# Taking one ScalarE square root behind two copies: the order of ScalarE's work in the third stage of a four-layer graph network

## The edit

In every step of `loop_e` but the last, ScalarE issues `s2_first(q + 1)` (two semaphore waits and one root of 128 x 7 elements) after the copy and the square of z1(q) and ahead of the squares of `p1_first`, instead of ahead of the wait for z1(q). The other engines' programs are the same.

```diff
                 A(YS[:, span(q), :], pYt, ACT.Copy).then_inc(s2["xTc"].sem, 1)
                 if more:
                     p1_second(q + (3 * EG + 1), i + (3 * EG // 2 + u), 1 - u)
-                if more:
-                    s2_first(q + 1)
                 wait(act, s2["z1"], s2["z1"].done(q))
                 hold(act)
                 if more:
                     A(Z[:, span(q), :], pZt, ACT.Copy, accum_out=col(S1, q)).then_inc(s2["zc"].sem, 1)
                     A(scratch(6), pZt, ACT.Square, accum_out=col(S2, q)).then_inc(s2["sq"].sem, 1)
+                    s2_first(q + 1)
                     p1_first(q + (3 * EG + 2), u)
```

## The computation

```python
x = layernorm(x + L0(x, src, dst, ...))
x = layernorm(x + L1(x, src, dst, ...))        # relu((D_dst^-1/2 * segment_sum(...)) @ W + b)
# inside L2, on edges:
h = concatenate([x[src], edge_attr], axis=1)
h = elu(batchnorm_train(h @ W1 + b1, g1, be1))  # statistics over all 12,500 edges
sums = segment_sum(h, dst)
...
x = layernorm(x + L2(...)); x = layernorm(x + L3(...))
```

## The kernel as it stood

| | before |
|---|---|
| time, median of 3 (range) | 1791.06 us (1790.11 to 1793.6) |
| profiled execution, its time | 1793.6 us |
| its span | 1791.2 us |
| TensorE busy | 1192.6 us, 67% |
| VectorE busy | 1210.5 us, 68% |
| ScalarE busy | 1065.3 us, 59% |
| GpSimd busy | 1000.2 us, 56% |
| stage of the change, first root of `s2_first` to last | 671.0 to 843.1 us, 14 roots |

### Its profile

One profiled execution on the slowest core, in us unless ns is written; L12 is line 12 of the kernel. 1 busy time (PEld: TensorE's weight loads), 2 busy tenths in 40 slices (PEclk: granted clock), 3 DMA queues, 4 the chain that ended last, 5 costly groups with the idle time before them and its releaser, 6 DMA issues. The chain is left out here.

```text
span 1791.2 us, 31884 instructions
## 1 busy us (share of the span) xinstructions
PE 1192.6 (67%) x6930; PEld 940.7 (53%) x6930; DVE 1210.5 (68%) x4359; ACT 1065.3 (59%) x4475; POOL 1000.2 (56%) x915
## 2 busy tenths in 40 slices
PE   2877565688377747777677756777978687885420
PEld 1544454577366635544566644556855565654420
DVE  6565465677288838887698862325569899997750
ACT  0332344688288835555677742227868688888960
POOL 4674577100466535553755416761168799984775
PEclk9897568799688968888787768888999899997655
DMA  3111445465355544444455546551269555554321
GB/s 108 52 46 30 133 138 147 119 175 155 95 139 160 159 124 138 129 132 131 124 162 165 175 136 196 173 156 62 72 215 339 170 176 170 169 175 130 96 74 38
DMA packets 267233, 245.58 MB, mean 137 GB/s; under 512 B 21170, under 2 KB 229950, under 8 KB 267186
## 3 DMA queue, kind: packets, MB, share of 16 engines
q1 hardware_dynamic: 245106, 207.24, 38.0%
q0 software_dynamic: 22080, 37.82, 7.8%
HBM read 145.88 MB, written 100.37 MB: 137 GB/s over the span
## 5 line engine op out<-in xcount | busy, mean ns | idle before, releaser
L604 POOL DMA_INDIRECT GS<-sums,IX x294 | 290.1, 987 | 117.4 <-issue 84.9
L604 POOL DMA_INDIRECT GS<-in_x,IX x196 | 199.5, 1018 | 75.9 <-issue 53.1
L1063 ACT ACTIVATE WK<-WK 128x128 f32<-128x128 f32 x490 | 143.9, 295 | 38.3 <-issue 18.6
L680 POOL TENSOR_SCALAR WK<-WK,bn2c 128x896 f32<-128x896 f32 x58 | 146.2, 2521 | 7.4 <-ACT WK L1399 7.3
L672 POOL TENSOR_TENSOR GS<-WK,pn 128x896 f32<-128x896 f32 x56 | 130.3, 2326 | 32.4 <-DVE WK L1915 30.3
L708 POOL DMA_INDIRECT out<-YS,OUTI x98 | 102.5, 1045 | 49.1 <-issue 28.3
L1063 ACT ACTIVATE WK<-pX 128x128 f32<-128x128 f32 x350 | 91.1, 291 | 64.3 <-DVE XM L1620 40.5
L634 POOL DMA_INDIRECT sums<-LR,REPI x4 | 4.1, 1024 | 222.9 <-issue 140.6
L785 PE MATMUL acc<-XM 128*128 128x129 f32 x392 | 64.7, 330 | 85.6 <-DVE XM L1620 85.3
L779 PEld LDWEIGHTS pX<-wM,WK 128*128 128x128 f32 x700 | 104.4, 235 | 22.7 <-issue 22.7
L779 PE MATMUL pX<-wM,WK 128*128 128x128 f32 x700 | 116.0, 331 | 0.0
(11 more groups left out here) (357 smaller groups left out, 3948.1 us busy)
## 6 DMA issues: line engine op xcount, KB each, us to landing
WK<-x_dram SPq DMA_DIRECT2D x60, 448.0 KB, 3.9
WK<-in_xT SPq DMA_DIRECT2D x58, 448.0 KB, 4.7
out<-GS SPq DMA_DIRECT2D x56, 448.0 KB, 3.2
sums<-PT SPq DMA_DIRECT2D x42, 448.0 KB, 3.0
x_dram<-XM SPq DMA_DIRECT2D x32, 448.0 KB, 4.7
x_dram<-WK SPq DMA_DIRECT2D x28, 448.0 KB
WK<-sums SPq DMA_DIRECT2D x28, 448.0 KB
sums<-PT SPq DMA_DIRECT2D x14, 462.0 KB, 4.0
```

Source lines behind the costliest of these rows:

```text
L604: pool.indirect_dma_start(GS[:, u, k, 0:width], None, rows_of, bass.IndirectOffsetOnAxis(ap=IX[:, u, k:k + 1], axis=0)).then_inc(gathered[ ...
L680: pool.tensor_scalar(scratch(2 + u), scratch(6 + u), bn2c[:, 1:2], None, ALU.add).then_inc(p2["xb"].sem, 1)
L1063: last = A(junk[:, k, 0:D], src_t[:, k, :], ACT.Square, accum_out=ss[:, k:k + 1])
```

## Timing with the edit

Run time went up by 0.91%.

The changed kernel takes 1802.99 us (median of 6, 1797.65 to 1810.38) against 1789.76 us (6 runs, 1788.28 to 1793.6) for the kernel before measured beside it: 13.2 us slower. The ratio is 1.0091, with an interval of 1.0065 to 1.0117; it takes in all 23 executions of the changed kernel on record (median 1806.79 us), and by it the loss is some 16 us. The profiled execution took 1803.62 us, its span is 1801.6 us.

A forecast was written before the change was run, and what follows sets the result against it. The prediction took a ring over VectorE, TensorE and ScalarE to bound each step. Step growth of 4 to 5 us plus 1.4 us in the last step gave 6 us, hence 1797 us, range 1793 to 1801.5.

The forecast's parts named there:

- What bounds a step: Stage step: a loop of waits over VectorE, TensorE and ScalarE sets its time; the moved root is not on it.
- The growth of one step: Each stage step: the root comes too late for VectorE, uses up 1.73 us of idle time, adds 0.3 to 0.4 us.
- The extra at the end: Last step of the stage: the delayed normalisation makes z1 wait longer for the transposed rows, some 1.4 us once more.
- the next gather: Stage steps: it starts 1.9 us later, which may add a little where its landing was close; no size given.
- The sum of the steps: Whole stage: 12 or 13 steps, each longer by 0.3 to 0.4 us, add 4 to 5 us.
- The other way out: Steps with z1 done before VectorE's variances: copy starts sooner, saving 0.5 to 1 us in a few; 1788 us.

## Afterwards

### Why the prediction had the direction right and the size too small

The change made the kernel 13.2 us slower (1802.99 against 1789.76 us; the ratio over all its executions is 1.0091, interval 1.0065 to 1.0117). The forecast was 1797 us, 6 us slower, with a range that ended at 1801.5 us. The main cause of the loss is TensorE's clock: the new order makes each step of the stage a little longer, and the stretches in which TensorE runs at 1.2 GHz then grow and fall on products that the step waits for. In the profiles the order by itself accounts for about 6 of the 16.9 us that the stage grew by, the clock for about 11 us.

**What bounds a step: right.** The prediction said that a ring sets the step: VectorE scales node rows, TensorE makes the node product and z1, ScalarE copies and squares z1 and takes the node squares and root, VectorE scales again; and that the moved root was not on it. The copy of z1 still waits for TensorE's z1 (54.3 us in all between 690 and 850 us, where it had been 14.0 us, since it took over the idle time ahead of the root). It gained nothing from no longer standing behind the root.

**The growth of one step: right.** Forecast were 0.3 to 0.4 us, from a root that VectorE gets about 1.9 us too late (measured: 1.85 us, as its reciprocal began 2.12 us after the copy of z1 instead of 0.27 us). From the copy of z1 to the next node reciprocal it is 4.56 us where it was 4.18 us, and steps three to five, 13.55 to 13.67 us before, took 13.89 to 13.99 us. With the root put between the copy and the square, close to when VectorE wants it, only 0.2 us remained, and the kernel was 5.1 us slower than before instead of 13.2 us.

**The extra at the end: right in kind.** Forecast were 1.4 us for the late transposed rows. They came 1.8 us later. But z1 of the last step then ran in part at 1.2 GHz (its first half 3.32 us instead of 1.74 us) and cost 2.4 us more, which the sum did not have. The forecast also left open a loss by the next gather, which starts 1.9 us later; VectorE waited once for gathered rows in this stage after its start, 0.8 us, and 0.7 us before, so that cost nothing.

**The sum of the steps: wrong.** The prediction multiplied 0.3 to 0.4 us by twelve or thirteen steps and got 4 to 5 us; measured were 13.0 us. The product holds only if TensorE keeps its pace, and a change of pace was put at nothing without a reason. It priced every product by a row of the kernel before, in which a step had one short stretch at 1.2 GHz and a granted clock of 0.87, and took that for a property of the step. In the changed kernel that lasted five steps. From the sixth on the granted clock is 0.76 to 0.78, the slow stretches are 6.8 us long instead of 3.4 us, and steps take 14.1 to 15.6 us. The 13.0 us divide as follows. Twelve times 0.36 us (13.96 us, the mean of the first five steps after, less 13.60 us, the mean of the last ten before, all at a clock of 0.87 to 0.88) is 4.3 us; the other 8.7 us are the clock. About 2 us of these are in the first two steps, which in the profile of before were short (12.90 and 12.08 us), as the products on the ring ran at 2.4 GHz there (the node product took 1.83 us). With the 1.8 and 2.4 us of the last step, the stage's 16.9 us are 6 us of order and 11 us of clock. The timed difference, 13.2 us, is smaller than that of the two profiled stages, and these profiles are one execution each. The profiled stage of before was a short one: in each of the seven other profiles the stage is longer than it by 1.1 to 6.1 us more than the timed medians differ. The two short steps may belong to that execution more than to the kernel, so the split is good to some us only.

**That it is mostly the clock and not the root's place.** Two runs bear on it from two sides. With the old order kept and only two unused roots put behind the square, so that ScalarE's part of the ring was 0.4 us longer and VectorE had its root early, the kernel was 10.0 us slower than before (ratio 1.0044, 1.0023 to 1.0065), and the twelve steps took 173.70 us at a clock of 0.82, the same as the changed kernel's 173.93 us at 0.81. With the new order kept and fifteen unused products per step added, most of them where TensorE had been idle, the granted clock rose to 0.95, and the kernel came down to 1792.24 us, 1.3 us over the kernel before, though it did more work. The old order with the same products took 1789.87 us: with the clock kept up, the new order costs 2.4 us by the medians, which their spread does not tell from zero, and 7.3 us by the one profiled stage of each (193.1 against 185.8 us), less than half of the 16.9 us that its profiled stage had cost without them. The added products do not only lift the clock: in every second step they are themselves what the step waits for, in both orders, so this pair bounds the clock's part and does not measure it. The closest evidence for the clock is in the timeline: from the fifth to the sixth step of the changed kernel, z1's second half moved from 4.53 to 6.04 us after the start of the node product, and the step grew by 1.6 us.

The granted clock rose with more work on TensorE (0.88 to 0.97 in the old order with the fifteen products) and fell with less (0.74 with six of the seven products per step of a sum off the ring left out), so in these runs idle time on TensorE lowered it and load did not. The mean clock alone does not give the time: at 0.74 the old order took 1791.89 us, as the slow time fell into idle time and on the node product, while the new order with the same products left out took 1808.99 us at 0.73, with z1 slow as well. The Trainium skill names the same dependence in "TensorE: Matmul & The Clock Gate", Part 1: a hardware block sets the clock, 1.2 or 2.4 GHz, by how busy TensorE has recently been. This case's runs agree, with 0.74, 0.88 and 0.97.

**The other way out.** The prediction's strongest case for a faster kernel was that in some steps z1 is done before VectorE's variances, so that the copy could start sooner. In the profile of before this was so for two copies only, the second and the third (they started 0.2 us after the root). It brought nothing: in the changed kernel TensorE's z1 came later in those steps (in the first of them with a node product of 2.56 us and a first half of z1 of 2.64 us, where it had been 1.83 and 1.67 us), and the copy waited 4.6 and 4.5 us for it.

What stays open: why the pattern of slow stretches holds for five steps in one kernel and ten in another. Steps of 13.7 to 13.9 us kept the short stretches for ten steps and steps of 13.9 to 14.0 us for five, which fits with a slow drift of the step against them. The rows show such a drift: over steps 3 to 12 of the kernel before, the node product shortens from 3.03 to 2.56 us and z1's first half grows from 2.16 to 2.64 us, so the slow stretch comes later in each step; over steps 1 to 5 of the changed kernel z1's first half shortens from 2.64 to 1.67 us, so the stretch comes earlier in each step, until in step 6 its length doubles. But no run varied the drift alone. Why the part of the program before the stage differed by 6 us between two profiles was not looked into either.

### What to carry to other kernels

Before pricing a shift of 0.3 us in a loop in which TensorE idles in every step, read the granted clock step by step, and ask on which products the slow stretches fall. If they fall on the ring, a small lengthening can cost two or three times its size, and the rows of before don't price it. Filling TensorE's idle time with unused products is a way to bound that share, if one counts what the added products cost themselves. And an instruction on which another engine waits is not free to move just because its own engine is idle in front of it: moved back by a copy and a square, this root used up all of VectorE's 1.7 us of slack.

### What was not expected of the hardware

Leaving TensorE work out lowered its clock and gained nothing: with 142 fewer matmul records in twelve steps (398 against 540) the granted clock went from 0.88 to 0.74 and the kernel from 1790.36 to 1791.89 us. Work added for no use was free in the old order (1789.87 against 1790.94 us) and gained 10.8 us in the new one (1802.99 to 1792.24 us, each beside its own runs of the kernel before, 1789.76 and 1790.94 us).
